# The first edge loop takes 22 groups of scattered rows instead of 11, the projection 13 instead of 24

## The chip, the cores and the metric

One core of a Trainium2 chip runs the whole program. Its engines are PE (TensorE, matmuls), DVE (VectorE), ACT (ScalarE), POOL (GpSimd, here the engine that issues every indirect DMA) and SP (SyncE, which issues the plain loads). The metric is device time of one execution in microseconds (us), the median of several runs.

## The reference, cut to what matters

Four graph layers run one after the other on 3125 nodes of 256 features and 53125 edges. Each layer gathers the rows of an edge's source node, works on them and sums into the destination node.

```python
edge_index = jnp.stack([src, dst])
h = jnp.maximum(_layernorm(x, axis=-1), 0.0)
x = x + _L0_gnn_ref(h, edge_index, edge_attr_64, ...)   # edge MLP, segment sum, node MLP, layer norm
h = jnp.maximum(_layernorm(x, axis=-1), 0.0)
x = x + _L1_gnn_ref(h, edge_index, edge_type_64, ...)   # attention over edges, softmax by destination
h = jnp.maximum(_layernorm(x, axis=-1), 0.0)
x = x + _L2_gnn_ref(h, edge_attr_64, ..., edge_index)   # attention with edge features; the two ends trade places
h = jnp.maximum(_layernorm(x, axis=-1), 0.0)
x = x + _L3_gnn_ref(h, edge_index, ...)                 # GAT step and a gate
```

The third layer sums over `src`, while the edge list comes sorted by `dst`. So the kernel needs the edge features a second time, in DRAM, in the order of the other end.

## The kernel before

Edges are worked in quads: a quad holds up to four edges for each of 128 nodes (one node per partition). A turn of a loop is 8 quads (`AQ`). There are 120 quads, so 15 turns, in every edge loop. The phases run in this order, with a barrier of all engines between them: lists and ranks, `make_tables(0)`, `edge_mlp` (the first edge loop), `update_nodes`, `attend(1)`, `project_out`, `attend(2)`, `share_softmax`, `make_tables(3)`, `gat_edges`, `gate_nodes`.

**The scattered rows.** The second copy of the edge features, `sorted_d`, is written row by row with indirect DMAs. The edge list is cut into 104 groups of 4 columns of 128 edges. `RowScatter` (from L831) serves a part of the groups in a phase. `load_group` (L847) is issued by SP: three plain DMAs, of 128 x 4 feature rows (L849), of 4-byte node numbers (L850) and of the target places (L851). `one` (L861, the DMA at L862) is issued by POOL and scatters one column, 128 rows of 272 bytes. Four of them finish a group. Nobody reads `sorted_d` before `attend(2)`. Before the change the 104 groups lie like this: 12 in `make_tables(0)`, 11 in `edge_mlp` (one for each of its first 11 turns, `ROW_TURNS`), 57 in `update_nodes` and the other 24 in `project_out`.

**The first edge loop.** For each quad SP waits until ring slot k (of `RING_0` = 4) is done, then loads the record of the quad (`rec`, L1187: which rows to gather, which block) and its features (`feat`, L1192). POOL waits for the record and issues four indirect gathers (L1219), 128 rows of 2 KB each, into `ring`. ACT condenses the features (L1248), copies what PE turned (L1261) and writes one of the start values (L1263). PE turns the features (L1276, L1277) and makes the sums in PSUM (L1281, L1290). DVE adds the gathered rows to those sums in two halves (L1310), applies the relu and accumulates (L1317, four times a quad), and then marks the slot as done, which lets SP load the record of the quad four further on. In the first 11 turns SP loads a group at the start of the turn, after it has seen that the scatters of the group before have landed, and POOL scatters one column behind each of the quads 1 to 4. In turns 11 to 13 there is no scatter. In the last turn (the `far` loop) each quad has a fifth indirect DMA, a gather of its features, and SP waits for its landing before it goes on to the next quad.

**The projection.** `project_out` is unrolled over 25 blocks of 128 nodes, in rounds. In a round PE turns and multiplies, ACT copies and takes roots, DVE normalises, makes the next layer's rows (L1437) and their statistics. POOL first scatters its share of columns (96 columns over 25 rounds) and then stores the row block that DVE made three rounds before its own count (L1386).

**The second attention's edge loop** (`attend(2)`) has five indirect DMAs a quad on POOL without a scatter: one of features (L1740) and four of rows (L1763), with a ring of 8 slots.

Of the kernel before, what the change touches and what calls it, by code (L numbers as in the profile page):

```python
# [38 lines left out]
EDGE_C = -(-N_EDGES // EDGE_P)  # L39
# [3 lines left out]
HERE = 4  # L43
# [7 lines left out]
RING = 8  # L51
ROW_RING = 5
MAKE_GROUPS, ROW_TURNS, UPDATE_GROUPS = 12, 11, 57
PROJECT_GROUPS = EDGE_C // HERE - MAKE_GROUPS - UPDATE_GROUPS - ROW_TURNS
TURNS_MIN = -(-(-(-N_EDGES // (QE * P))) // AQ)
NG_PAD = -(-(STEPS_MAX + AQ + P) // P) * P
DUMMY = NL
# [138 lines left out]
class Steps:  # L196
# [63 lines left out]
    def turns(self, eng):  # L260
        return eng.value_load(self.S[f"rec_turns{self.i}"][0:1, 0:1], min_val=1, max_val=NG_PAD // P)
# [678 lines left out]
def uses(t, q, ring):  # L940

    return t * (AQ // ring) + (q // ring + 1)


def hold(eng, sem, value):

    eng.wait_ge(sem, value)
    eng.nop(nofuse=True)
# [199 lines left out]
def edge_mlp(nc, S, A):  # L1148

    with ExitStack() as ctx:  # L1150
        ph = Phase(nc, ctx, "edge0")
        rec = ph.sb("rec", [P, RING_0, REC], I32)
        feat = ph.sb("feat", [P, RING_0, QE, EROW])
        scattered = RowScatter(ph, S, A, MAKE_GROUPS, ROW_TURNS, 1)
        dense = ph.sb("dense", [P, 2, QE, ED])
        featT = ph.sb("featT", [P, 2, 2, P])
        ring = ph.sb("ring", [P, RING_0, QE, D2])
# [21 lines left out]
        with nc.Block() as block:  # L1179
            @block.sync  # L1180
            def _(sp):
                for h in range(2):
                    sp.dma_start(w_edge[h * ED:(h + 1) * ED, :], A["L0_gnn_eW1"][2 * D:2 * D + ED, :]).then_inc(s_w, 16)
                def load(t, q):
                    k = q % RING_0
                    sp.wait_ge(s_done[k], uses(t, q, RING_0))
                    sp.dma_start(rec[:, k, :], S["rec_d0"][:, bass.ds(t * AQ + q, 1), :].rearrange("p a f -> p (a f)")).then_inc(s_rec[k], 16)  # L1187

                n, m = turns(sp), kept(sp)
                def load_kept(t, q):  # L1190
                    load(t, q)
                    sp.dma_start(feat[:, q % RING_0, :, :].rearrange("p s f -> p (s f)"),  # L1192
                                 S["feat_d"][:, bass.ds(t * AQ + q, 1), :].rearrange("p a f -> p (a f)")).then_inc(s_feat[q % RING_0], 16)

                sp.wait_ge(scattered.cleared, 1)
                with nc.Fori(0, ROW_TURNS, engines=[sp.engine], hint_back_edge=True) as t:
                    hold(sp, scattered.stored[0], t * (16 * HERE))
                    scattered.load_group(sp, 0, t)
                    for q in range(AQ):
                        load_kept(t, q)  # L1200
                with nc.Fori(ROW_TURNS, m, engines=[sp.engine], hint_back_edge=True) as t:
                    for q in range(AQ):
                        load_kept(t, q)
                with nc.Fori(0, far(sp), engines=[sp.engine], hint_back_edge=True) as t:
                    for q in range(AQ):
                        load(t + m, q)
                        hold(sp, s_far[q % RING_0], uses(t, q, RING_0) * 16)
                        sp.nop().then_inc(s_feat[q % RING_0], 16)
                sp.wait_ge(s_done[0], uses(n, 0, RING_0))
                sp.dma_start(feat[:, 0, :, :].rearrange("p s f -> p (s f)"), S["feat_d"][:, 0, :]).then_inc(s_feat[0], 16)  # L1210
                sp.dma_start(S["deg_d"].rearrange("(b p) -> p b", p=P), S["deg_l"][:, :], allow_slow_non_contiguous=True).then_inc(s_degrees, 16)
                sp.wait_ge(s_degrees, 16)

            @block.gpsimd
            def _(pool):
                def rows(t, q):
                    k = q % RING_0
                    for s in range(QE):
                        pool.indirect_dma_start(out=ring[:, k, s, :], out_offset=None, in_=S["tab0"][:, :],  # L1219
                                                in_offset=bass.IndirectOffsetOnAxis(ap=rec[:, k, R_SRC + s:R_SRC + s + 1], axis=0)).then_inc(s_g[k][s // 2], 16)  # L1220

                n, m = turns(pool), kept(pool)
                with nc.Fori(0, ROW_TURNS, engines=[pool.engine], hint_back_edge=True) as t:
                    for q in range(AQ):
                        hold(pool, s_rec[q % RING_0], uses(t, q, RING_0) * 16)
                        rows(t, q)
                        if q == 1:
                            hold(pool, scattered.loaded[0], (t + 1) * 48)
                        if 1 <= q <= HERE:
                            scattered.one(pool, 0, q - 1)  # L1230
                with nc.Fori(ROW_TURNS, m, engines=[pool.engine], hint_back_edge=True) as t:
                    for q in range(AQ):
                        hold(pool, s_rec[q % RING_0], uses(t, q, RING_0) * 16)
                        rows(t, q)
                with nc.Fori(0, far(pool), engines=[pool.engine], hint_back_edge=True) as t:
                    for q in range(AQ):
                        k = q % RING_0
                        hold(pool, s_rec[k], uses(t + m, q, RING_0) * 16)
                        pool.indirect_dma_start(out=feat[:, k, :, :].rearrange("p s f -> p (s f)"), out_offset=None, in_=A["edge_all"][:, :],
                                                in_offset=bass.IndirectOffsetOnAxis(ap=rec[:, k, R_QUAD:R_QUAD + 1], axis=0)).then_inc(s_far[k], 16)  # L1240
                        rows(t, q)
                scattered.finish(pool)
# [246 lines left out]
def update_nodes(nc, S, A):  # L1489
# [4 lines left out]
    with ExitStack() as ctx:  # L1494
        ph = Phase(nc, ctx, "update")
        ROWS_N = UPDATE_GROUPS * HERE
        scattered = RowScatter(ph, S, A, MAKE_GROUPS + ROW_TURNS, UPDATE_GROUPS, 2)
        Y = S["big2"][:, :, 0:D]
        sumsT = ph.sb("sumsT", [P, 4, P])
        hT = ph.sb("hT", [P, 2, 2, P])  # L1500
# [450 lines left out]
def project_out(nc, S, A):  # L1951

    L, heads = "L1_gnn_", 4
    with ExitStack() as ctx:
        ph = Phase(nc, ctx, "project")
# [5 lines left out]
        psT = [ph.ps(f"psT{i}", [P, 512]) for i in range(2)]  # L1961
        psY = [ph.ps(f"psY{i}", [P, 512]) for i in range(2)]
        ROWS_N = PROJECT_GROUPS * HERE
        scattered = RowScatter(ph, S, A, MAKE_GROUPS + UPDATE_GROUPS + ROW_TURNS, PROJECT_GROUPS)
        N = NextTables(ph, S, A, 2, Y, rows[:, 1, :], rows[:, 2, :])
        s_w, s_w_norm, s_v, s_n, s_T, s_mT, s_Y, s_y = (ph.sem(n) for n in (
            "weights_loaded", "norm_loaded", "dve_step", "normalised", "turned", "turned_copied", "out_sums", "y_ready"))
# [460 lines left out]
def graph_network(nc, A, out):  # L2428
    with ExitStack() as ctx:
        S = shared(nc, ctx)  # L2430
        with ExitStack() as lists:
            shared_by_lists(nc, lists, S)
            first_steps(nc, S, A)
            steps = [Steps(nc, lists, S, i) for i in range(2)]
            order_nodes(nc, S, A, steps[0])
            rank_edges(nc, S, A, *steps)
        make_tables(nc, S, A, 0)
        edge_mlp(nc, S, A)
        update_nodes(nc, S, A)
        attend(nc, S, A, 1)  # L2440
        project_out(nc, S, A)
        attend(nc, S, A, 2)
        share_softmax(nc, S, A)
        make_tables(nc, S, A, 3)
        with ExitStack() as gate:
            gate_weights(nc, gate, S)
            gat_edges(nc, S, A)
            gate_nodes(nc, S, A, out)
# [18 lines left out]
```

## Time and profile before

| | us |
|---|---|
| median of 3 runs | 5240.9 |
| lowest, highest | 5223.6, 5247.38 |
| the profiled execution | 5223.39 |
| its span, first to last instruction | 5221.5 |

| engine | busy share of the span |
|---|---|
| PE | 58% |
| DVE | 56% |
| POOL | 52% |
| ACT | 18% |

The page gives busy time by engine, then the span in 40 slices, then the groups of instructions with what ended their idle time. The granted TensorE clock is printed as a share of 2.4 GHz; in this trace it stands at either of two levels, 1.2 or 2.4 GHz, and a share in between is a mean over a stretch. Ends of matmuls are modelled. A DMA appears on the engine that issues it, with the time of the issue and not of the transfer. A wait is given the name of the tile whose semaphore ended it; semaphore numbers are used again by later phases, so a name like `feat_d<-state` on a wait of the first edge loop says only that a DMA was taken to have ended it.

### The profile page before, as it was taken

Reading aid. Unit: us, or ns where it says so; the run is one execution under the profiler, and the core shown is the slowest. Engines: PE = TensorE matmul, PEld = TensorE weight load, DVE = VectorE, ACT = ScalarE, POOL = GpSimd, SP = SyncE. Lnnn points to the kernel's source line nnn. Section 1 sums busy time; section 2 is a strip of 40 time slices with the busy share of each in tenths; the row PEclk is TensorE's granted clock in tenths of the full one; section 3 lists DMA queues with packets and bytes.
Section 4 is the critical chain, followed back from the end, with each engine's and each line's share of the span. In section 5 each row is a group of like instructions: output and inputs, shape, how many; then the busy total and the mean of one; then the engine's idle time right before and its main releaser. Section 6 shows DMA issues by size and latency. Waiting matters only on the chain. (4 is left out here: it accounts for less than half of the span.)

```text
span 5221.5 us, 59078 instructions
## 1 busy us (share of the span) xinstructions
PE 3006.5 (58%) x13465; PEld 1734.0 (33%) x13465; DVE 2931.2 (56%) x6759; ACT 942.3 (18%) x2732; POOL 2691.6 (52%) x2789
## 2 busy tenths in 40 slices
PE   4525687877867775777678675666666642000005
PEld 4414222222235553444444443334343431000003
DVE  8846276766842222666566663555555564554554
ACT  0110111111211111333333321111111111000003
POOL 0772565655644454545545364555555525656562
PEclk7555898988988887888888797888888866555557
DMA  3853365555652223544445323444444423333331
GB/s 135 249 188 108 103 171 162 166 157 156 189 116 45 46 46 85 147 134 142 141 136 154 89 68 101 138 141 131 136 140 142 133 58 89 87 83 89 83 86 34
DMA packets 418425, 627.24 MB, mean 120 GB/s; under 512 B 254045, under 2 KB 275650, under 8 KB 417296
## 3 DMA queue, kind: packets, MB, share of 16 engines
q0 software_dynamic: 173536, 520.88, 35.0%
q1 hardware_dynamic: 236336, 76.88, 6.2%
q10 hardware_dynamic: 8448, 28.18, 1.7%
q8 instruction: 53, 0.87, 0.1%
q14 instruction: 52, 0.43, 0.0%
HBM read 548.80 MB, written 76.56 MB: 120 GB/s over the span
## 5 line engine op out<-in xcount | busy, mean ns | idle before, releaser
L1843 PE MATMUL edge_psS<-edge_terms,ident 128*128 128x256 f32 x1952 | 576.8, 448 | 605.5 <-DVE edge_psS L1887 564.0
L1843 PEld LDWEIGHTS edge_psS<-edge_terms,ident 128*128 128x128 f32 x1952 | 425.1, 225 | 820.7 <-DVE edge_psS L1887 656.8
L1219 POOL DMA_INDIRECT edge_ring<-tab,edge_rec x480 | 464.6, 968 | 349.0 <-DMA edge_rec<-rec_d 188.8
L2204 POOL DMA_INDIRECT state<-tab,edge_rec x480 | 454.9, 948 | 306.2 <-issue 160.6
L1281 PE MATMUL edge_psX<-state,ident 128*128 x720 | 400.5, 668 | 138.7 <-DVE edge_ring L1310 92.4
L1763 POOL DMA_INDIRECT state<-tab,edge_rec x360 | 341.2, 948 | 265.5 <-DMA edge_rec<-rec_d 162.6
L1915 DVE TENSOR_TENSOR edge_prod<-edge_psX,state 128x1024 f32<-128x1024 f32 x240 | 293.9, 1225 | 321.3 <-DMA tab<-project_next_row,lane_i 174.7
L2376 PE MATMUL gate_psT<-ident,gate_hb 128*128 128x128 f32 x50 | 10.2, 292 | 779.8 <-ACT gate_hb L2337 779.8
L1310 DVE TENSOR_TENSOR edge_ring<-edge_psX,edge_ring 128x1024 f32<-128x1024 f32 x240 | 293.8, 1224 | 242.3 <-DMA feat_d<-state 144.7
L1882 DVE TENSOR_TENSOR edge_terms<-state,edge_psW 128x1024 f32<-128x1024 f32 x180 | 219.7, 1221 | 321.2 <-ACT edge_psW L1820 201.5
L1763 POOL DMA_INDIRECT state<-tab,edge_feat x360 | 341.2, 948 | 109.8 <-issue 109.8
L1862 PE MATMUL edge_psX<-state,ident 128*128 128x512 f32 x720 | 344.2, 599 | 14.5 <-issue 11.2
L1799 ACT ACTIVATE state<-edge_psS 128x256 f32 x242 | 93.0, 384 | 1425.5 <-remote 769.6
L1290 PE MATMUL edge_psX<-edge_w_edge,edge_featT 64*128 64x512 f32 x960 | 282.7, 667 | 44.6 <-issue 24.9
L1923 DVE TENSOR_REDUCE edge_cat<-edge_prod 128x16 f32<-128x1024 f32 (+1 forms) x240 | 290.6, 1211 | 9.1 <-issue 9.1
L1857 PE MATMUL edge_psX<-edge_w_edge,edge_featT 64*128 64x256 f32 x1920 | 292.1, 425 | 2.6 <-ACT edge_featT L1774 2.6
L1740 POOL DMA_INDIRECT edge_feat<-sorted_d,edge_rec x122 | 115.6, 947 | 332.1 <-DMA edge_rec<-rec_d 312.6
L862 POOL DMA_INDIRECT sorted_d<-update_row_out,update_row_idx x228 | 222.1, 974 | 90.7 <-issue 70.0
L2376 PEld LDWEIGHTS gate_psT<-ident,gate_hb 128*128 128x128 f32 x50 | 7.2, 149 | 783.1 <-ACT gate_hb L2337 780.6
L1281 PEld LDWEIGHTS edge_psX<-state,ident 128*128 128x128 f32 x720 | 125.4, 201 | 321.7 <-issue 286.0
L1857 PEld LDWEIGHTS edge_psX<-edge_w_edge,edge_featT 64*128 64x128 f32 x1920 | 178.0, 201 | 111.3 <-issue 97.4
L1763 POOL DMA_INDIRECT edge_ring<-tab,edge_rec x120 | 113.7, 947 | 184.3 <-DMA edge_rec<-rec_d 152.9
(471 smaller groups left out, 6253.7 us busy)
## 6 DMA issues: line engine op xcount, KB each, us to landing
feat_d<-state SPq DMA_DIRECT2D x32, 528.0 KB
sorted_d<-state SPq DMA_DIRECT2D x7, 2380.0 KB
edge_feat<-feat_d SPq DMA_DIRECT2D x113, 132.0 KB
state<-tab,edge_rec POOLq DMA_INDIRECT x840
state<-src_rows ACTq DMA_DIRECT2D x26, 512.0 KB
state<-low_rows ACTq DMA_DIRECT2D x26, 512.0 KB
edge_ring<-tab,edge_rec POOLq DMA_INDIRECT x600
update_row_out<-in_edge_all SPq DMA_DIRECT2D x57, 128.0 KB
```

The lines of the kernel that those rows point to most:

```text
L862: pool.indirect_dma_start(out=self.S["sorted_d"][:, :], out_offset=bass.IndirectOffsetOnAxis(ap=self.idx[:, k, j:j + 1], axis=0), in_=self ...
L1219: pool.indirect_dma_start(out=ring[:, k, s, :], out_offset=None, in_=S["tab0"][:, :], in_offset=bass.IndirectOffsetOnAxis(ap=rec[:, k, R_S ...
L1281: pe.matmul(psX[:, 2 * h + i, :], S["ident"][:, :], blk(S["big2"], b), start=True, stop=False)
L1290: last = pe.matmul(psX[:, 2 * h + i, :], featT[lo:lo + ED, k % 2, h, :], w_edge[lo:lo + ED, :], start=False, stop=True, skip_group_check=( ...
L1310: dve.tensor_tensor(both, psX[:, 2 * h:2 * h + 2, :], both, ALU.add).then_inc(s_xr, 1)
L1763: pool.indirect_dma_start(out=ring[k][:, s, :], out_offset=None, in_=S[f"tab{layer}"][:, :], in_offset=node_of(k, s)).then_inc(s_g[k], 16)
L1843: last = pe.matmul(so_far, S["ident"][:, :], terms[:, s, :], start=False, stop=(s == QE - 1), skip_group_check=True)
L1857: pe.matmul(psX[k % 2][:, s % 2, s // 2, :], featT[lo:lo + ED, k % 4, s // 2, :], w_edge[lo:lo + ED, :], start=(s < 2), stop=False, skip_g ...
L1862: last = pe.matmul(psX[k % 2][:, a, :, :], S["ident"][:, :], ring[k % RING].rearrange("p (c a) f -> p a c f", a=2)[:, a, :, 0:D], start=Fa ...
L1915: dve.tensor_tensor(prod[:, :, :].rearrange("p (c a) d -> p a c d", a=2), psX[k % 2][:, :, :, :], blk(S["big"], b)[:, 0:D].unsqueeze(1).un ...
L1923: scored = step.put(dve.tensor_reduce(score[:, 0:QE, :].rearrange("p s h -> p (s h)"), prod[:, :, :].rearrange("p s (h d) -> p (s h) d", d ...
L2204: pool.indirect_dma_start(out=ring[:, k, s, :], out_offset=None, in_=S["tab3"][:, :], in_offset=bass.IndirectOffsetOnAxis(ap=rec[:, k, R_S ...
```

## The change

The first edge loop gets two buffers for groups instead of one. In each of its first 11 turns SP loads two groups at the start of the turn, each after the scatters of the group that last used its buffer have landed, and POOL scatters one column behind each of the 8 quads, quads 0 to 3 from the first group and 4 to 7 from the second. So it takes 22 groups, and the projection keeps 104 - 12 - 57 - 22 = 13. The part of `update_nodes` and its number of groups stay; only the place in the list from which it takes them moves by 11.

```diff
 MAKE_GROUPS, ROW_TURNS, UPDATE_GROUPS = 12, 11, 57
-PROJECT_GROUPS = EDGE_C // HERE - MAKE_GROUPS - UPDATE_GROUPS - ROW_TURNS
+ROW_GROUPS = 2 * ROW_TURNS
+PROJECT_GROUPS = EDGE_C // HERE - MAKE_GROUPS - UPDATE_GROUPS - ROW_GROUPS
...
-        scattered = RowScatter(ph, S, A, MAKE_GROUPS, ROW_TURNS, 1)
+        scattered = RowScatter(ph, S, A, MAKE_GROUPS, ROW_GROUPS, 2)
...
                 with nc.Fori(0, ROW_TURNS, engines=[sp.engine], hint_back_edge=True) as t:
-                    hold(sp, scattered.stored[0], t * (16 * HERE))
-                    scattered.load_group(sp, 0, t)
+                    for h in range(2):
+                        hold(sp, scattered.stored[h], t * (16 * HERE))
+                        scattered.load_group(sp, h, t * 2 + h)
                     for q in range(AQ):
                         load_kept(t, q)
...
                         rows(t, q)
-                        if q == 1:
-                            hold(pool, scattered.loaded[0], (t + 1) * 48)
-                        if 1 <= q <= HERE:
-                            scattered.one(pool, 0, q - 1)
+                        if q % HERE == 0:
+                            hold(pool, scattered.loaded[q // HERE], (t + 1) * 48)
+                        scattered.one(pool, q // HERE, q % HERE)
...
-        scattered = RowScatter(ph, S, A, MAKE_GROUPS + ROW_TURNS, UPDATE_GROUPS, 2)
+        scattered = RowScatter(ph, S, A, MAKE_GROUPS + ROW_GROUPS, UPDATE_GROUPS, 2)
...
-        scattered = RowScatter(ph, S, A, MAKE_GROUPS + UPDATE_GROUPS + ROW_TURNS, PROJECT_GROUPS)
+        scattered = RowScatter(ph, S, A, MAKE_GROUPS + UPDATE_GROUPS + ROW_GROUPS, PROJECT_GROUPS)
```

## Rows read from the trace of the kernel before

**Rows 1.** Groups by line: busy us, mean ns, idle us before and releasers.

```profile
L1219 POOL DMA_INDIRECT edge_ring<-tab,edge_rec x480 | 464.6, 968 | 349.0 <-DMA edge_rec<-rec_d 188.8 <-issue 160.2
...
L862 POOL DMA_INDIRECT sorted_d<-project_row_out,project_row_idx x96 | 95.4, 993 | 41.2 <-issue 29.0 <-DMA project_row_idx<-place_i 12.2
...
L862 POOL DMA_INDIRECT sorted_d<-edge_row_out,edge_row_idx x44 | 44.3, 1006 | 13.4 <-issue 13.4
```

**Rows 2.** Busy time of each engine by stretch; (x) counts instructions.

```profile
core 0: us, PE busy (x) PEld busy (x) DVE busy (x) ACT busy (x) POOL busy (x), PEclk, DMA share, GB/s
692.00:1297.07 605.07, 469.72 (x1284) 150.83 (x1285) 418.20 (x480) 105.20 (x240) 349.55 (x359) 0.90 0.57 162
1297.07:1397.28 100.21, 88.44 (x258) 28.44 (x258) 83.62 (x96) 21.12 (x48) 61.45 (x65) 1.00 0.66 190
1451.34:1509.80 58.46, 42.01 (x118) 13.06 (x116) 41.82 (x49) 9.82 (x21) 26.70 (x29) 0.92 0.64 123
...
3300.00:4200.00 900.00, 587.33 (x2480) 363.66 (x2479) 494.54 (x1134) 146.91 (x426) 490.79 (x518) 0.82 0.48 137
2981.11:3169.68 188.57, 125.75 (x408) 71.83 (x407) 114.59 (x386) 34.94 (x112) 112.28 (x114) 0.87 0.24 64
```

**Rows 3.** Waits in the ten scatter turns 692.00:1297.07: total us, times, longest.

```profile
DVE edge_ring L1310 <- DMA feat_d<-state: 113.3, 17, 14.0
```

**Rows 4.** Timeline of POOL in turn 3: start, us, instruction, idle before.

```profile
802.86 0.97 POOL L1219 DMA_INDIRECT edge_ring<-tab,edge_rec  x1 [1.18 <-issue]
...
807.90 0.99 POOL L862 DMA_INDIRECT sorted_d<-edge_row_out,edge_row_idx  x1 [0.30 <-issue]
...
825.62 0.94 POOL L1219 DMA_INDIRECT edge_ring<-tab,edge_rec  x1 [0.30 <-issue]
837.90 0.95 POOL L1219 DMA_INDIRECT edge_ring<-tab,edge_rec  x1 [11.33 <-DMA edge_rec<-rec_d]
```

**Rows 5.** Timeline of DVE over the same stretch.

```profile
816.76 0.69 DVE L1317 SCALAR_TENSOR_TENSOR state<-edge_ring,edge_psS 128x512 f32 x1
829.69 1.22 DVE L1310 TENSOR_TENSOR edge_ring<-edge_psX,edge_ring 128x1024 f32<-128x1024 f32 x1 [12.24 <-DMA feat_d<-state]
```

**Rows 6.** Timelines of PE and of ACT over the same stretch.

```profile
825.24 0.27 PE L1277 MATMUL edge_psT<-ident,edge_dense 128*128 128x128 f32 x1
...
829.81 0.38 ACT L1261 ACTIVATE edge_featT<-edge_psT 128x256 f32<-128x256 f32 x1 [9.47 <-DMA feat_d<-state]
```

**Rows 7.** Timelines of POOL and DVE at the stall of turn 6.

```profile
992.22 0.99 POOL L862 DMA_INDIRECT sorted_d<-edge_row_out,edge_row_idx  x1 [0.30 <-issue]
...
995.94 1.22 DVE L1310 TENSOR_TENSOR edge_ring<-edge_psX,edge_ring 128x1024 f32<-128x1024 f32 x1 [13.97 <-DMA feat_d<-state]
```

**Rows 8.** Timelines of POOL and DVE in turn 11, without scatters.

```profile
1300.69 0.94 POOL L1219 DMA_INDIRECT edge_ring<-tab,edge_rec  x1 [1.04 <-DMA edge_rec<-rec_d]
...
1310.41 1.22 DVE L1310 TENSOR_TENSOR edge_ring<-edge_psX,edge_ring 128x1024 f32<-128x1024 f32 x1 [0.22 <-DVE state L1317]
...
1316.24 1.22 DVE L1310 TENSOR_TENSOR edge_ring<-edge_psX,edge_ring 128x1024 f32<-128x1024 f32 x1 [0.22 <-DVE state L1317]
```

**Rows 9.** Timelines of SP and POOL at the loop's start.

```profile
612.28 0.43 SPq L849 DMA_DIRECT2D edge_row_out<-in_edge_all  x1
...
614.55 0.36 SPq L1187 DMA_DIRECT2D edge_rec<-rec_d  x1
...
616.91 0.99 POOL L1219 DMA_INDIRECT edge_ring<-tab,edge_rec  x1 [16.93 <-DMA edge_rec<-rec_d]
```

**Rows 10.** Timelines of POOL and DVE in the projection.

```profile
3004.50 0.97 POOL L862 DMA_INDIRECT sorted_d<-project_row_out,project_row_idx  x1 [0.31 <-issue]
...
3009.28 0.69 DVE L1437 TENSOR_TENSOR project_next_row<-project_next_psA,project_next_b_row 128x512 f32<-128x512 f32 x1 [5.40 <-PE project_next_psA L1482]
...
3015.54 0.69 DVE L1437 TENSOR_TENSOR project_next_row<-project_next_psA,project_next_b_row 128x512 f32<-128x512 f32 x1 [0.86 <-issue]
3021.80 0.69 DVE L1437 TENSOR_TENSOR project_next_row<-project_next_psA,project_next_b_row 128x512 f32<-128x512 f32 x1 [0.85 <-PE project_next_psA L1482]
```

## Prediction

> **What bounds the kernel now.** The phases are divided by barriers, so only the two that the change touches matter, and each is read by itself. The page's shares (PE 58%, DVE 56%, POOL 52%) name no bound. I read first the busy times by stretch, then the timelines inside the stretches.
>
> *The first edge loop.* DVE runs six instructions a quad, so the 480 and 96 DVE instructions of the first two stretches in [rows 2] are 80 and 16 quads. With scatters that is 605.07/80 = 7.56 us a quad, 60.5 a turn; without, 100.21/16 = 6.26 a quad, 50.1 a turn. A scatter turn has four scatters more and costs 10.4 us more. DVE needs the same work in both (418.20/80 = 5.23 busy a quad and 83.62/16 = 5.23), and undisturbed quads follow each other every 5.83 us [rows 8]. The loss is one kind of wait: 113.3 us in 17 waits of L1310 over the ten turns [rows 3], 11.3 a turn, about all of the 10.4.
>
> What is this wait? In turn 3 DVE ends a quad at 817.45 and goes on only at 829.69 [rows 5]. PE's last turned tile was finished at 825.51 by the model, and ACT, which needs nothing else for its copy of it, starts at 829.81 [rows 6]. So two engines that wait for different things go on within 0.12 us of each other, and the moment has another mark: POOL's run of indirect DMAs, 19 from 802.86 to 826.56 with 0.30 us between them, has just ended for want of a free slot, and starts again only at 837.90, after a record arrives [rows 4]. Turn 6 is alike: POOL's last issue ends at 993.21, DVE goes on at 995.94 after 13.97 us [rows 7]. I read it so: **when POOL issues indirect DMAs for long without a pause, what PE hands over (and with it DVE and ACT) comes late, until the run ends and 2.7 to 3.1 us have passed.** In the turns without scatters POOL pauses for a record ahead of each quad (1.04 us at 1300.69) and DVE does not stop [rows 8]. What inside the chip does this the rows do not say; for the price I need only that it goes with the runs.
>
> Why scatters bring such runs: POOL's four gathers take 4 x 1.25 = 5.0 us (0.95 busy and 0.30 to the next), under DVE's 5.83, so POOL waits each time. A scatter (0.99 + 0.30 = 1.29 us) makes it 6.3, over 5.83, so records lie ready and POOL never pauses [rows 4, 8].
>
> *The projection.* Its end is DVE's: rows follow every 6.26 us when nothing disturbs them (3015.54 to 3021.80). From the first row (2981.11, the start of the stretch) to the third (3009.28) two rounds took 28.2 us instead of 12.5, and POOL's run of scatters had ended at 3005.47 just before [rows 10]. All 24 rounds took 188.57 [rows 2] instead of 24 x 6.26 = 150.2: 38.4 us lost, 15.7 of them in that first run.
>
> **The change part by part.**
>
> (1) *44 scatters come to the edge loop, one behind every quad.* Their issue, 44 x 1.29 = 57 us of POOL, is not hidden by an idle POOL: the idle time in [rows 1] (188.8 us on records) is the answer to stalls and to DVE's pace. Each quad of these turns now has 6.3 us of POOL against 5.83 of DVE, so POOL becomes the bound and its runs are limited only by the ring of 4 slots and by the turn's end. A turn of POOL alone is 8 x 6.3 = 50.4 us. Each stall adds the pause that follows it, 11.33 us in [rows 4].
>
> (2) *A wait is added on SP.* At the start of a turn SP waits for the second group's scatters, the last of which stands behind quad 7, issues that group's three loads (2.27 us, 612.28 to 614.55), and only then the record of quad 0. Queued behind it are all records and features of the turn; POOL waits for them, then DVE. POOL's pause at the turn is at most 2.7 to 3.1 us of landing [rows 4 to 7] + 2.27 + 2.36 from record to gather (614.55 to 616.91) [rows 9] = 7.3 to 7.7; say 7.5. If a stall ends there anyway, its 11.33 us cover this.
>
> So a turn is: one stall within it and the pause at its end, 50.4 + 11.3 + 7.5 = 69.2; or two stalls, the second covering the pause, 50.4 + 2 x 11.33 = 73.1. The nearest measured row agrees with the lower: the second attention's loop, five indirect DMAs a quad, made 518 of them in 900 us [rows 2], that is 103.6 quads at 8.69 us, 69.5 for eight. There DVE has less to do (494.54/103.6 = 4.77 busy a quad against 5.23), so here it should be slower rather than faster. Ends 69.2 and 73.1; I take 71, nearer to the middle: 71 - 60.5 = +10.5 a turn, **+115.5 us** in eleven (ends +96 and +139). The first turn, which starts cold, is counted like the others.
>
> (3) *Loop start.* The second group's loads stand ahead of the first record: **+2.3 us** [rows 9]. The memset of the second buffer lies beside them.
>
> (4) *The projection loses 44 scatters and 33 plain loads.* POOL has 52 columns over 25 rounds: 2.08 + 1 store, 3.08 x 1.28 = 3.9 us a round, under 6.26, so it waits for DVE in every round and no long run arises, but for the first eight columns and the first rows (some 14 us). The 44 x 1.28 = 56 us of issue are worth nothing by themselves, since the rounds end on DVE and not on POOL; what goes is lost time of the kind above. Ends: the first run alone, -15.7, and all that is lost, -38.4. The late rounds lose time with no scatter near, so I take **-25**.
>
> (5) The update's groups only shift in the list: nothing.
>
> Sum: 115.5 + 2.3 - 25 = **+93 us**. On the profiled execution (5223.4, of which 1.9 lie outside the span) that is 5316. The median of the three runs is 17.5 above it, so the predicted median is 5240.9 + 93 = **5334**. Its own range is +96 + 2.3 - 38.4 = +60 to +139 + 2.3 - 15.7 = +126, 5301 to 5367.
>
> *A rule against my reading.* The Trainium skill, SBUF — State Buffer, section Who interferes with whom, says that PE and ACT never wait on anyone and that DMA never contends with a compute engine; only GpSimd and DVE share a port pair. By that rule POOL's runs could not hold up PE, and the turn would come out as in rival A. The trace speaks against it so far, with the 12.24 and 13.97 us at which DVE goes on as POOL's run ends.
>
> **The rivals.**
>
> A. *Faster: no stalls, POOL alone bounds.* The new pause at the turn's end, or records that come one by one, break the runs. Then a turn is 50.4 + 7.5 = 57.9 us. The last turn speaks for it: five indirect DMAs a quad, and eight quads in 58.46 [rows 2]. There, however, SP waits for a landing in every quad and so breaks every run, which it does not do in the changed turns. Price (57.9 - 60.5) x 11 = -29, with +2.3 and -25: -52, 5189. It decides as soon as runs stay under some ten DMAs.
>
> B. *The projection gives nothing.* The rounds are disturbed by something else than scatters; for it, the rounds late in the phase that are long without them. +115.5 + 2.3 = +118, 5359.
>
> C. *Half and half.* Runs break in some turns: a turn near the mean of 57.9 and 71, 64.5, so +4 x 11 = +44, with +2.3 and -25: +21, 5262; with better luck in the projection 5248.
>
> That the change does not do what it says has no room: the columns move by constants.
>
> **How the numbers follow.** Forecast 0.62, A 0.15, B 0.12, C 0.11. About 0.5%, 26 us, is what a measurement of this kernel can tell from no change. Slower by more: forecast and B and a small part of C, 0.77. Within: most of C, 0.09. Faster: nearly all of A, 0.14. The range leaves out A and the tails: from 5225 (the low side of C) to 5385 (B with 73.1 a turn would be 5382).
>
> **What would show each step.** In the changed kernel's stretches: ten scatter turns of 692 to 731 us instead of 605 (step 1), with POOL's runs of 15 to 20 indirect DMAs and DVE going on 2 to 3 us after each; under 585 for ten turns is rival A. SP's second group load at the start of a turn should come after POOL's eighth scatter, and POOL's first gather of the turn some 7.5 us after it (step 2). The projection's 24 rounds should take about 164 us, with the third row 12.5 to 16 us after the first (step 4). The forecast is wrong if turns without long runs still stop, or if turns with them do not.

## The result, and the profile after

The changed kernel took 5320.74 us in the median of ten runs (5288.45 to 5344.74), the kernel before 5244.14 in the same comparison. The ratio is 1.014, interval 1.0107 to 1.0173: slower by 1.4%, 76.6 us between the medians. Forecast were +93 and 5334.

The profiled execution of the changed kernel took 5322.98 us. Its span and the two stretches that the change touches are to be read first. By stretch (columns as in [rows 2]): the ten scatter turns after the first, the two turns without scatters behind them, the last turn, and the 24 rounds of the projection.

```profile
core 0 of [0], span 5321.1 us
core 0: us, PE busy (x) PEld busy (x) DVE busy (x) ACT busy (x) POOL busy (x), PEclk, DMA share, GB/s
696.58:1398.69 702.11, 489.74 (x1285) 156.20 (x1283) 418.17 (x481) 104.68 (x240) 393.19 (x404) 0.83 0.51 145
1398.69:1497.96 99.27, 89.38 (x256) 28.67 (x256) 83.66 (x96) 21.01 (x48) 60.52 (x64) 0.98 0.65 190
1548.77:1614.69 65.92, 43.58 (x117) 13.66 (x116) 41.81 (x48) 9.52 (x21) 29.02 (x30) 0.85 0.66 118
3099.77:3263.99 164.22, 125.55 (x408) 71.77 (x407) 114.44 (x385) 35.06 (x112) 67.29 (x69) 0.90 0.17 55
```

Against [rows 2]: the ten turns went from 605.07 to 702.11 us, +9.7 a turn, and DVE's work in them is the same (418.20 and 418.17). POOL has 43.6 us more of issues, which is the 40 scatters at 1.01 us and their few neighbours at the edges; the turns grew by more than twice that. PE's work in them took 20 us longer (469.72 and 489.74 busy), at a mean granted clock of 0.83 instead of 0.90; the prediction has no term for this, and no run separates it from the stalls, in which PE stands. The turns without scatters did not change (100.21 and 99.27). The projection's rounds went from 188.57 to 164.22.

The scatters by place, in the view of groups by line (columns as in [rows 1]):

```profile
L863 POOL DMA_INDIRECT sorted_d<-edge_row_out,edge_row_idx x88 | 88.8, 1010 | 26.8 <-issue 25.9 <-DMA edge_rec<-rec_d 0.9
L863 POOL DMA_INDIRECT sorted_d<-project_row_out,project_row_idx x52 | 51.3, 986 | 27.8 <-issue 15.6 <-DMA project_row_idx<-place_i 12.2
```

88 and 52 where [rows 1] has 44 and 96: what the change says it moves is what it moves. DVE's waits in the ten turns (columns: total us, times, longest):

```profile
DVE edge_ring L1311 <- remote: 179.2, 24, 17.2
DVE edge_ring L1311 <- PE edge_psX L1291: 52.0, 29, 8.2
```

The first line answers to [rows 3], 113.3 us in 17 waits. Only the name of the releaser differs; in neither kernel does a releaser that the view knows explain the wait, and "remote" is this view's name for that. These waits alone grew by 65.9 us. The second line had 23.5 us in the kernel before:

```profile
DVE edge_ring L1310 <- PE edge_psX L1290: 23.5, 18, 3.4
```

Together the two kinds grew by 94.4 of the 97 us.

One of the unexplained waits, in turn 3 (the first turn is turn 0). First POOL's timeline, as in [rows 4] (start, us, instruction, idle before):

```profile
824.99 0.97 POOL L1221 DMA_INDIRECT edge_ring<-tab,edge_rec  x1 [6.46 <-DMA edge_rec<-rec_d]
...
849.01 0.99 POOL L863 DMA_INDIRECT sorted_d<-edge_row_out,edge_row_idx  x1 [0.30 <-issue]
861.34 0.97 POOL L1221 DMA_INDIRECT edge_ring<-tab,edge_rec  x1 [11.33 <-DMA edge_rec<-rec_d]
```

Then DVE, PE and ACT over the same stretch:

```profile
836.32 0.69 DVE L1318 SCALAR_TENSOR_TENSOR state<-edge_ring,edge_psS 128x512 f32 x1
853.13 1.22 DVE L1311 TENSOR_TENSOR edge_ring<-edge_psX,edge_ring 128x1024 f32<-128x1024 f32 x1 [16.13 <-remote]
```

```profile
838.02 0.27 PE L1278 MATMUL edge_psT<-ident,edge_dense 128*128 128x128 f32 x1
854.51 3.78 PE L1282 MATMUL edge_psX<-state,ident 128*128 x4 [16.22 <-DVE edge_ring L1311]
```

```profile
853.25 0.38 ACT L1262 ACTIVATE edge_featT<-edge_psT 128x256 f32<-128x256 f32 x1 [16.57 <-DMA feat_d<-state]
```

POOL issues 20 indirect DMAs from 824.99 to 850.00 without a pause. PE's turned tile is finished at 838.29 by the model, ACT reads it at 853.25, and DVE goes on at 853.13: both 3.1 to 3.3 us after POOL's run ends. It is the picture of [rows 4 to 7], with a run of 20 where [rows 4] has 19.

The trace also records when semaphores were updated (most updates, not all). PE reports the two halves of a quad's sum by one semaphore and the turned tile by another. These three updates stand at 853.11, 853.19 and 853.23. By the model PE had finished the three pieces at 835.81, 837.92 and 838.29, and between the first and the second it has six matmuls, 2.1 us by the model, which do not fit into 0.08 us. So PE's work had been done, and the report of it came late, all at once. Other long stalls end alike (1204.57, 1204.64 and 1204.68 in turn 8; 829.67, 829.75 and 829.79 for the stall of [rows 5]).

The turn's start, on SP and on POOL:

```profile
673.02 0.39 SPq L850 DMA_DIRECT2D edge_row_out<-in_edge_all  x1
...
682.96 0.39 SPq L850 DMA_DIRECT2D edge_row_out<-in_edge_all  x1
...
685.11 0.36 SPq L1188 DMA_DIRECT2D edge_rec<-rec_d  x1
```

```profile
678.69 0.99 POOL L863 DMA_INDIRECT sorted_d<-edge_row_out,edge_row_idx  x1 [0.31 <-issue]
687.41 0.97 POOL L1221 DMA_INDIRECT edge_ring<-tab,edge_rec  x1 [7.74 <-DMA edge_rec<-rec_d]
```

SP loads the first group at 673.02 and then stands until 682.96, when the eighth scatter (issued until 679.68) has landed; the record follows at 685.11 and POOL gathers at 687.41. Its pause is 7.74 us.

In the projection, rows as in [rows 10], the first three of the phase:

```profile
3099.77 0.69 DVE L1438 TENSOR_TENSOR project_next_row<-project_next_psA,project_next_b_row 128x512 f32<-128x512 f32 x1 [0.85 <-issue]
3106.58 0.69 DVE L1438 TENSOR_TENSOR project_next_row<-project_next_psA,project_next_b_row 128x512 f32<-128x512 f32 x1 [1.32 <-PE project_next_psA L1483]
3112.59 0.69 DVE L1438 TENSOR_TENSOR project_next_row<-project_next_psA,project_next_b_row 128x512 f32<-128x512 f32 x1 [0.79 <-PE project_next_psA L1483]
```

The third row follows 12.8 us after the first, where it took 28.2 before.

The span grew by 99.6 us, more than the medians' 76.6. The first edge phase grew by 104.3 (first to last instruction of PE, DVE and ACT in it: 901.4 and 1005.7), the projection's phase lost 19.1 (214.5 and 195.4), and 12.0 lie in the first attention's loop, which the change does not touch (885.5 and 897.5 from POOL's first gather to its last).

### The profile page after: what moved, and what is told of

Its sections match the earlier page's. It is cut to its first block and busy times, and to the rows that moved or that the text cites. A ratio compares the mean times of both kernels' runs of the same rounds, so it can differ in the third digit from the quotient of the medians.

```text
span 5321.1 us, 59145 instructions
## 1 busy us (share of the span) xinstructions
PE 3039.8 (57%) x13465; PEld 1745.5 (33%) x13465; DVE 2928.6 (55%) x6759; ACT 940.8 (18%) x2732; POOL 2694.9 (51%) x2789
## 5 line engine op out<-in xcount | busy, mean ns | idle before, releaser
L1291 PE MATMUL edge_psX<-edge_w_edge,edge_featT 64*128 64x512 f32 x960 | 302.6, 710 | 132.0 <-ACT edge_featT L1262 72.4
```

The costliest lines, as they stand in the source:

```text
L1291: last = pe.matmul(psX[:, 2 * h + i, :], featT[lo:lo + ED, k % 2, h, :], w_edge[lo:lo + ED, :], start=False, stop=True, skip_group_check=( ...
```

## The experiments

The kernels e1 to e4 were timed in one lot with the kernel before (5219.3 us there), e5 to e8 in a second (5359.8), e9 to e11 in a third (5221.7), e12 by itself (5228.0). So ratios are compared, and stretches within one of these lots.

**e1, the edge part alone.**

```diff
-PROJECT_GROUPS = EDGE_C // HERE - MAKE_GROUPS - UPDATE_GROUPS - ROW_GROUPS
+PROJECT_GROUPS = EDGE_C // HERE - MAKE_GROUPS - UPDATE_GROUPS - ROW_TURNS
...
-        scattered = RowScatter(ph, S, A, MAKE_GROUPS + UPDATE_GROUPS + ROW_GROUPS, PROJECT_GROUPS)
+        scattered = RowScatter(ph, S, A, MAKE_GROUPS + UPDATE_GROUPS + ROW_TURNS, PROJECT_GROUPS)
```

> The edge loop as in the changed kernel, the projection with its 24 groups as before (11 of them write the same rows to the same places a second time, so the result stays the same). Theory (the parts add up, as the two traces show them): the edge phase stays near 1005.7 us and the projection goes back from 195.4 to about 214.6, so before + 104, near 5345. By the terms of the prediction it would be before + 118. Rival (the projection's rounds are disturbed by something else than scatters): the projection stays near 195 and the kernel comes out at the changed kernel's time, near 5321.

Ratio 1.0217 (1.0169 to 1.0265), 103.9 us over the kernel before, where the theory had 104 and the rival 77. The ten turns and the projection's 24 rounds, by stretch:

```profile
698.29:1396.39 698.10, 483.80 (x1284) 154.50 (x1283) 418.45 (x481) 105.06 (x240) 392.28 (x403) 0.83 0.53 145
3067.41:3260.97 193.56, 130.13 (x408) 74.78 (x407) 114.51 (x385) 34.95 (x112) 111.43 (x114) 0.84 0.24 62
```

The edge phase is that of the changed kernel (1006.1 us) and the projection's phase goes back to 222.2. So the change is a loss of about 2% in the edge loop, of which the projection gives a part back, and it gives it back because of its scatters: rival B falls.

**e2 and e3, pauses for POOL in the changed kernel.** In e2 POOL waits behind every quad for the quad's last gather to land, in e3 (the `if`) behind every second.

```diff
                         scattered.one(pool, q // HERE, q % HERE)
+                        if q % 2:      # e3 only
+                            hold(pool, s_g[q % RING_0][1], uses(t, q, RING_0) * 32)
```

> The changed kernel, but POOL waits behind each scatter until the last gather of that quad has landed, so it pauses some 0.85 us behind every five indirect DMAs and has no longer run. Theory (PE's results come late only in long runs of POOL): DVE's waits of 10 us and more vanish in these turns, POOL alone bounds them: 8 x (6.3 + 0.85) + 7.5 = 65 us a turn, ten turns near 650 instead of 702, the kernel 50 us faster than the changed one, near 5270. Rival (it is the load of DMAs as such, or POOL's time, that costs): the stalls stay, each quad pays 0.85 more, ten turns near 770, the kernel near 5390.

> The same pause, but only behind every second quad, so runs are at most ten indirect DMAs, 12.6 us. Theory: 50.4 + 4 x 0.85 + 7.5 = 61 us a turn if ten are still short enough, 68 if the run's end already stalls PE in each; ten turns 610 to 680, so the kernel 20 to 90 us under the changed one. Rival (load as such): four pauses more a turn, ten turns near 735, the kernel 35 us over the changed one.

e3: ratio 1.0056 (1.0027 to 1.0085), the ten turns 644.1 us against 698.1 in e1 in the same lot. POOL's timeline in turn 4, and DVE's waits:

```profile
903.41 0.95 POOL L1221 DMA_INDIRECT edge_ring<-tab,edge_rec  x1 [0.30 <-issue]
904.66 0.99 POOL L863 DMA_INDIRECT sorted_d<-edge_row_out,edge_row_idx  x1 [0.30 <-issue]
907.70 0.97 POOL L1221 DMA_INDIRECT edge_ring<-tab,edge_rec  x1 [2.05 <-issue]
...
918.00 0.95 POOL L1221 DMA_INDIRECT edge_ring<-tab,edge_rec  x1 [0.30 <-issue]
919.26 0.99 POOL L863 DMA_INDIRECT sorted_d<-edge_row_out,edge_row_idx  x1 [0.30 <-issue]
923.07 0.97 POOL L1221 DMA_INDIRECT edge_ring<-tab,edge_rec  x1 [2.83 <-DMA edge_ring<-tab,edge_rec]
```

```profile
DVE edge_ring L1313 <- PE edge_psX L1293: 108.9, 31, 12.9
DVE edge_ring L1313 <- issue: 36.3, 34, 11.1
DVE edge_ring L1313 <- remote: 31.1, 18, 3.8
```

The same DMAs in the same order, with more waits than before, take 54 us less. The unexplained waits fall from 179.2 us with a longest of 17.2 to 31.1 with a longest of 3.8; the long ones that are left, 11 to 13 us, are the turn's end. The reading does not hang on the view's name for the releaser. In the changed kernel 28 of ACT's 80 copies of PE's turned tile in the ten turns start more than 1 us after both PE's tile (by the model) and ACT's instruction before were done, 222.5 us in sum and 15.0 at the longest; in e3 29 do, but 67.6 us in sum and 5.0 at the longest. A turn is 64.4: 50.4 + 3 x 2.4 + the pause at its end. So the pause behind a scatter was sized wrongly in the expectation (0.85; it is 2.05 to 2.83), and the mechanism was right.

e2 shows the same from the other side: ratio 1.0198 (1.0168 to 1.0227), ten turns 721.8 us. Its waits:

```profile
DVE edge_ring L1312 <- PE edge_psX L1292: 131.3, 15, 14.1
DVE edge_ring L1312 <- DMA edge_ring<-tab,edge_rec: 125.0, 64, 5.4
```

No wait on "remote" is among them any more, and none of ACT's 80 copies starts more than 0.3 us late. The first line's long waits are the turns' ends; otherwise DVE waits for gathers, since POOL now needs about 50.4 + 7 x 2.4 + 7 = 74 us a turn. A pause that costs what a stall costs gains nothing, and the expected 650 were missed by the size of the pause alone.

**e4, the second group's load behind quad 3.**

```diff
-                    for h in range(2):
-                        hold(sp, scattered.stored[h], t * (16 * HERE))
-                        scattered.load_group(sp, h, t * 2 + h)
                     for q in range(AQ):
+                        if q % HERE == 0:
+                            hold(sp, scattered.stored[q // HERE], t * (16 * HERE))
+                            scattered.load_group(sp, q // HERE, t * 2 + q // HERE)
                         load_kept(t, q)
```

> The changed kernel, but SP loads the second group behind the record of quad 3 and not at the turn's start, so that the start of the turn waits for no landing. Theory (runs of POOL set the turn, and the pause at the turn's end was breaking them): the pause of 7.7 us goes, but runs go on over the turn's end and further stalls take its place: 69.5 (the rate of the second attention's loop) to 73 us a turn, ten turns 695 to 730 instead of 702, the kernel within 30 us of the changed one. Rival (the pause is time lost on top of the rest): ten turns 702 - 77 = 625, the kernel near 5244.

Ratio 1.0066 (1.0034 to 1.0098), ten turns 668.4 us against 698.1 in e1: between the two. DVE's unexplained waits stay:

```profile
DVE edge_ring L1311 <- remote: 167.4, 23, 14.9
```

Of the 7.7 us of the pause some 3 a turn are saved. DVE's unexplained waits are no more than in e1 (186.1 us in 24), so further stalls, as the theory had them, are not what takes the rest. POOL's waits for records fall from 173.3 us to 140.0, by the same 3 a turn, and six of the ten turns still start with a pause of POOL of 3.5 to 5.3 us. The added wait of SP is thus a part of the price, but the smaller one.

**e6, both edits of e3 and e4.**

> The changed kernel with both edits: POOL's pause behind every second quad, and the second group loaded behind the record of quad 3. Theory: without long runs no stall takes the place of the pause at the turn's end, so it is saved whole: 50.4 + 4 x 2.4 = 60 us a turn, ten turns near 600 instead of the 644 with the first edit alone, the kernel some 45 us under that one and 10 to 20 under the kernel before. Rival (the later load brings its own stalls, as it did without the pauses): ten turns 630 to 670, the kernel no faster than with the pauses alone.

Ratio 0.9961 (0.9935 to 0.9986): with both edits the changed kernel is a little under the kernel before. Its interval overlaps that of e5 (below), which pauses the kernel before, so a gain by the moved groups themselves is not shown. The ten turns took 624.2 us in the slower second lot (615.5 in the kernel e7, whose edge loop is that of before). They did not reach 600; some lateness is left:

```profile
DVE edge_ring L1313 <- remote: 97.5, 24, 10.2
```

**e5, the kernel before with two pauses a turn.**

```diff
                             scattered.one(pool, 0, q - 1)
+                        if q in (2, 4):
+                            hold(pool, s_g[q % RING_0][1], uses(t, q, RING_0) * 32)
```

> The kernel before (four scatters a turn), but POOL waits behind the second and the fourth scatter of a turn until the last gather of that quad has landed, as in the pauses measured just now (2.0 to 2.8 us each). Theory (PE's results come late only in long runs of POOL, and that is the whole price of the scatters before): the stalls of 10 us vanish; POOL needs 8 x 5.0 + 4 x 1.3 + 2 x 2.4 = 50 us a turn and DVE 8 x 5.83 = 47, so 50 to 54 a turn, ten turns 500 to 540 instead of 605, the kernel 70 to 110 us under the one before. Rival (the scatters' traffic delays PE, whatever the run): two pauses are added, ten turns near 650, the kernel 50 us over the one before.

Missed: ratio 0.9986 (0.9956 to 1.0016), ten turns 595.0 us against 615.5 without the pauses (e7, same lot).

```profile
DVE edge_ring L1312 <- DMA feat_d<-state: 97.6, 20, 13.2
```

The stalls are still there (100.1 us in 24 waits in e7). POOL's timeline shows why: long runs form between the pauses, such as 12 DMAs from 779.91 to 795.15, the three quads behind the second pause, which have no scatter at all, and 14 from 800.04 to 817.35, up to the first pause of the next turn. It is not the scatter that has to be followed by a pause, but the run that has to be broken, wherever it lies.

**e8 and e11, a shorter pause.** The third gather gets a semaphore of its own, and POOL waits for that one, in e8 behind every second quad, in e11 behind each.

```diff
-                            ...).then_inc(s_g[k][s // 2], 16)
+                            ...).then_inc(s_third[k] if s == 2 else s_g[k][s // 2], 16)
...
+                        if q % 2:      # e8 only
+                            hold(pool, s_third[q % RING_0], uses(t, q, RING_0) * 16)
```

> The changed kernel with a pause behind every second quad, but a shorter one: POOL waits for the third gather of the quad and not for the fourth (the third has a semaphore of its own, which DVE waits for too), so the pause is some 1.25 us shorter, about 1.1 us. It tells whether any pause ends a run or whether everything issued must have landed first. Any pause: no stalls, 50.4 + 3 x 1.1 + 7 = 61 us a turn, ten turns near 607, 37 under the longer pause. Everything must have landed: stalls come back as in the changed kernel, ten turns 660 to 710.

> The changed kernel with the short pause (POOL waits for the third gather, 1.1 us more between the last issue and the next) behind every quad instead of every second. It tells two readings of the short pause's failure apart. Rate: PE's results are late only when POOL issues more than a certain number of indirect DMAs per us (ten in 13.8 us stalled, ten in 15 us did not, nor four in 6.0); five in 7.4 us is below that: no stalls, 50.4 + 7 x 1.1 + 7 = 65 us a turn, ten turns near 651. Drain: everything issued must have landed before the next run, and 1.4 us is too short for that: stalls come back, ten turns 700 to 760.

e8: ratio 1.0117 (1.0083 to 1.0151), ten turns 691.8 us. POOL pauses some 1 us behind ten (here 1.09), and PE's lateness runs on through the pause:

```profile
771.48 0.99 POOL L863 DMA_INDIRECT sorted_d<-edge_row_out,edge_row_idx  x1 [0.30 <-issue]
773.57 0.97 POOL L1222 DMA_INDIRECT edge_ring<-tab,edge_rec  x1 [1.09 <-issue]
```

```profile
769.51 0.69 DVE L1323 SCALAR_TENSOR_TENSOR state<-edge_ring,edge_psS 128x512 f32 x1
782.30 1.23 DVE L1316 TENSOR_TENSOR edge_ring<-edge_psX,edge_ring 128x1024 f32<-128x1024 f32 x1 [12.11 <-remote]
```

e11: ratio 1.0043 (1.0018 to 1.0068), ten turns 631.6 us, with few unexplained waits:

```profile
DVE edge_ring L1315 <- remote: 24.1, 15, 4.5
```

About one microsecond behind five is mostly enough, and behind ten it is not. That speaks for the reading by rate and against the one by which everything must have landed. But the two kernels' rates are near each other (ten in 13.6 us from 759.94 to 773.57 in e8, five in mostly 7.0 to 7.5 in e11), so a limit in DMAs per microsecond is not shown.

**e12, half the bytes.**

```diff
-  pool.indirect_dma_start(out=ring[:, k, s, :], out_offset=None, in_=S["tab0"][:, :],
+  pool.indirect_dma_start(out=ring[:, k, s, 0:D], out_offset=None, in_=S["tab0"].rearrange("n (h d) -> (n h) d", h=2),
```

> The changed kernel, but each gather of the first edge loop fetches rows of 1 KB instead of 2 KB (this leaves out half of every row and takes the other half from another node's row; DVE adds zeros there). POOL issues as many indirect DMAs, in the same order; the bytes in flight are halved. It tells apart what in a long run holds PE's results up. Number of DMAs issued: the waits of DVE stay, ten turns 660 to 710, the kernel near the changed one, 1.010 to 1.016 of the one before. Bytes in flight: the waits vanish as with the long pause, POOL alone bounds, ten turns 575 to 600 (rival A of the prediction), the kernel at 0.985 to 0.995 of the one before.

Ratio 1.018 (1.0123 to 1.0237). The ten turns by stretch, and DVE's waits in them:

```profile
701.92:1394.26 692.34, 497.30 (x1287) 158.52 (x1283) 418.33 (x480) 104.52 (x240) 391.04 (x403) 0.83 0.33 85
```

```profile
DVE edge_ring L1313 <- remote: 184.8, 32, 12.8
```

The DMA engines' share falls from 0.51 to 0.33 and the rate from 145 to 85 GB/s, and the waits stay (179.2 before the edit). What holds PE's results up goes with the number of indirect DMAs that POOL issues, or with their rows (128 each in both kernels), not with their bytes.

**e7, e9 and e10, the same pause in the attention loops.** If the lateness goes with runs, it must be found where no scatter is. POOL waits behind every second quad of an attention loop, in the kernel before, for that quad's last gather: in the second attention (e7), in the first (e9); e10 is e6 with both.

```diff
                         rows(t, q)
+                        if layer == 2 and q % 2:      # e9: layer == 1; e10: both
+                            hold(pool, s_g[q % RING], uses(t, q, RING) * 64)
```

> The kernel before with its first edge loop and projection untouched; in the second attention's loop POOL waits behind every second quad until the last gather has landed, some 3.7 us, since nothing is issued behind that gather. Theory (the same lateness of PE sets that loop's 8.69 us a quad): runs are at most ten, PE's results come in time, POOL bounds: (10 x 1.25 + 3.7)/2 = 8.1 us a quad, 900 us of that loop hold 111 quads and not 103.6, and the kernel is some 70 us under the one before. Rival (that loop is bound by its own chain of ACT, PE and DVE): a pause of 3.7 us in every second quad is added to it, up to 220 us slower.

> The kernel before; in the first attention's loop (four indirect gathers a quad, runs of twelve and stalls of PE of 8 to 17 us in the trace of before) POOL waits behind every second quad for its last gather to land, 3.7 us. Theory (the lateness goes with runs, in any loop): POOL bounds at (8 x 1.25 + 3.7)/2 = 6.85 us a quad or the loop's own work takes over a little above it; 120 quads in 820 to 860 us instead of the 885 from the first gather to the last, the kernel 25 to 65 us under the one before. Rival (that loop is bound by its own chain): the pauses add up to 1.85 a quad, up to 200 us slower.

> The changed kernel with the pause behind every second quad and the later second group, and in both attention loops a pause behind every second quad. Theory: the gains add up: 0.4% in the first edge loop and the projection, 2.2% in the second attention, and 0.5 to 1.2% in the first: 0.96 to 0.97 of the kernel before. Rival (the gain in one loop is given back in the next): 0.975 to 0.98.

Ratios 0.9775 (0.9742 to 0.9808), 0.9812 (0.978 to 0.9844) and 0.9626 (0.9587 to 0.9665). The attention loops by stretch, from POOL's first gather to its last, in the third lot. Left as it was, the first in e11 and then the second in e9:

```profile
2071.20:2956.40 885.20, 635.27 (x2546) 386.29 (x2547) 542.93 (x1257) 292.39 (x952) 454.11 (x480) 0.84 0.51 143
```

```profile
3091.30:4136.00 1044.70, 674.97 (x2806) 417.23 (x2804) 553.33 (x1267) 165.39 (x477) 565.39 (x598) 0.81 0.49 136
```

With the pauses, in e10 (the edge loop's ten turns, first attention, second attention):

```profile
670.28:1280.10 609.82, 484.47 (x1280) 154.47 (x1276) 418.54 (x481) 105.58 (x240) 389.55 (x401) 0.91 0.60 165
2034.60:2841.40 806.80, 655.75 (x2604) 391.00 (x2606) 555.98 (x1289) 297.62 (x969) 454.08 (x480) 0.91 0.56 156
3075.50:4030.00 954.50, 736.74 (x2851) 439.45 (x2851) 569.74 (x1299) 169.76 (x489) 566.91 (x598) 0.86 0.53 149
```

A wait that is added to POOL, and removes no work, takes 78 us off the first loop and 90 off the second. Both kernels gained more than expected (2.2% in e7 for 70 us or 1.3%, 1.9% in e9 for 0.5 to 1.2%). The late reports are there without a scatter, and the pauses cut them. In the first loop as it was, 104 of the 286 recorded updates of PE's semaphores come more than 3 us after the end of the work by the model, the latest 10.4 us; in e10 51 of 295 do, the latest 5.2. In the second it is 113 of 304, the latest 19.8, and in e10 57 of 309, the latest 8.8. The granted clock rises too (0.84 to 0.91 and 0.81 to 0.86), and what part of the gain is PE's speed no run separates.

The gains of the loops add up for the most part (0.9961 x 0.9775 x 0.9812 = 0.955, measured 0.963), and e10 beats both the kernel before and the changed one.

## Why the prediction was right, and where it was not

*What bounds.* Right, and now shown and not only read: the price of the scatters is PE's results that come late in POOL's long runs. e3 takes the runs away and the waits go; e12 takes half the bytes away and they stay. That DVE waits "until the run ends and 2.7 to 3.1 us have passed" held at 853.13. As a rule it is too simple: in e8 a run that ends for 1.09 us does not let PE go on, and in turn 3 of the kernel before ACT goes on in the middle of the run of [rows 4], with PE's tile finished by the model at 812.81:

```profile
819.14 0.38 ACT L1261 ACTIVATE edge_featT<-edge_psT 128x256 f32<-128x256 f32 x1 [7.86 <-DMA feat_d<-state]
```

*Step (1), the turn.* Forecast 71 us and +10.5, with ends of 69.2 and 73.1; measured 70.2 and +9.7. The terms held too: every turn starts with a pause of POOL of 6.4 to 8.9 us and has one or two more of over 4 us within, and POOL's waits for records are 180.1 us in the ten turns, 18.0 a turn, where the lower end has 11.3 + 7.5 = 18.8. From one turn's first gather to the next one's the ten took 65.3 to 72.0 us. By the end of DVE's eighth quad they took 57.8 to 82.1, since a stall falls on one side of that mark or the other; the four of 58 are not rival A's turn. That the second attention's loop has nearly the same figure (69.5 for eight quads) is partly luck: it has no such pause at a turn's start, and e4, which makes that pause shorter, takes 66.8.

*The failed term.* "The first turn, which starts cold, is counted like the others": it went from 68.4 to 70.6, +2.2 and not +10.5. POOL's timeline has a run of 24 DMAs at the loop's start before (616.91 to 647.37) and one of 25 after (619.66 to 651.25): that turn already had its long stall. Its 8.3 us and 0.8 in each of the other ten turns are missing from the sum; the last four turns grew by 3.3, and so the edge phase has +104.3 and not +117.8.

*Step (2), SP's wait.* 7.5 forecast, 7.74 at 687.41. What it costs on top of the stalls is less: e4 moves the second group's load away from there and saves 3.0 us a turn; most turns keep a shorter pause there, and the 4.7 left over are not shown to be a price of the wait.

*Step (3).* From SP's first group load to POOL's first gather 6.75 us (612.91 to 619.66) against 4.63 in [rows 9]: +2.1 for +2.3.

*Step (4), the projection.* The 24 rounds took 164.2 for a forecast of 163.6, and the third row came within the given 12.5 to 16 us. The phase lost 19.1 and not 24.4: its first row comes 1.3 us later, and 3.9 lie behind the last row (below), which the sum had left out. In the other lots the phase went from 220 to 227 us with 24 groups to 193 to 201 with 13.

*The rivals.* A (5189) would need ten turns under 585; they took 702.1. By the rule of the Trainium skill that stands beside it (SBUF — State Buffer, Who interferes with whom: PE and ACT never wait on anyone, and DMA never contends with a compute engine) the turns would have come out so; here ACT stood 16.57 us with PE's tile finished by the model at 838.29, and the measurement decides. The Trainium skill states this rule of the ports of SBUF; no run here shows what holds PE's report up, or that it is a port. B fell with e1. C has a turn of 64.5 us, 5.7 under the measured one, and runs that break in some turns; here every one of the ten had a run of 15 or 20.

## What to carry to other kernels

Where POOL issues indirect DMAs back to back, look at PE's consumers: if DVE and ACT go on together just after POOL's run ends, POOL's lead is paid for by PE, and POOL should wait for a landing every eight or ten DMAs. Moving such DMAs to a stretch in which POOL looks idle lengthens POOL's runs there; what they cost is the stalls, not their issue time. The pause has a price too (2 to 3 us each here), so as few as will break the runs.

## What the runs showed of the hardware that was not expected

That PE's results are late in such runs was read from the trace; how much there is to win by it was not expected: e10 takes 3.7% less than the kernel before, and its only other edit is the change itself with a later load. It does not depend on the bytes of the DMAs (e12). By the update times it is the report of PE's work that is late, and not the work. What in the chip holds it up is left open.

In e3 POOL issued again 3.3 to 4.1 us after the issue of a gather of 256 KB had ended (904.36 to 907.70, 918.95 to 923.07). For the second of them the trace records the last update by the landing at 922.27, 3.3 us after the issue, and POOL's next issue 0.80 us after that. The Trainium skill, DMA: Bandwidth & Descriptors, section Anatomy of one DMA — SWDGE (gpsimd) path, gives some 2.0 us and bytes / 436e3 for one such DMA, so an estimate of 2.6 us for it. The landing took 0.7 us longer here, behind eight other indirect DMAs of its run; with the 0.80 us it is what the pauses of e2 and e3 came from.

POOL's last instruction of the projection takes longer when less was scattered. The lines of that instruction (count, then shortest, median and longest in ns), before and after:

```profile
L1969 POOLq DRAIN  x1: 2426/2426/2426, 3173.8 to 3173.8; - x1
```

```profile
L1970 POOLq DRAIN  x1: 6343/6343/6343, 3268.1 to 3268.1; - x1
```

In e1, with 24 groups, it was 2.43 us again; in e3, e6 and e8, with 13, 6.34. The cause stays open.

The same kernel took 5219 us in one lot and 5360 in another, more than the change is worth. The record gives one chip number for the lots with 5360 and 5222 us, so it is not shown that the chip makes the difference.
